# The end behind the last aggregation of a two-layer graph network: one shared step for all stages, or each stage written out

### Which function is being tuned?

```python
def _L0_gnn_ref(x, edge_row, edge_col, edge_vals, weight):
    msgs = x[edge_col] * edge_vals[:, None]
    agg = jax.ops.segment_sum(msgs, edge_row, num_segments=n)
    return agg @ weight
def _L1_gnn_ref(x, edge_attr, u, W1, b1, g1, be1, W2, b2, g2, be2, W3, b3, edge_index, batch):
    agg = jax.ops.segment_sum(edge_attr, edge_index[1], num_segments=n)
    h = jnp.concatenate([x, agg, u_exp], axis=1)
    h = _layer_norm(jax.nn.relu(h @ W1 + b1), g1, be1)
    h = _layer_norm(jax.nn.relu(h @ W2 + b2), g2, be2)
    return h @ W3 + b3
x = _layernorm(x + _L0_gnn_ref(x, src, dst, edge_weight, L0_gnn_weight), axis=-1)
x = _layernorm(x + _L1_gnn_ref(x, edge_attr_128, u, W1, b1, ..., edge_index, batch0), axis=-1)
```

### What does the change do?

The steps b = 25 to 28 are written out. Each stage k has its own semaphores for every link and its own PSUM bank, and every operation in them is issued for one stage alone; round r of the written part is step 25 + r. In each list the last tile's stage r comes early. In step 24 the normed rows and the result are written by VectorE (they were by ScalarE), the three transposes of round 0 stand in front of the last but one aggregation, and one-stage instructions replace those that covered several stages. The arithmetic is the same. The diff:

```diff
@@ -235,6 +235,8 @@
         sum_ps, hidden_ps = (banks[k][0:W, 0:2 * D].rearrange("p (s d) -> p s d", d=D) for k in (5, 6))
         layer_ps = [sum_ps[:, 0, :], hidden_ps[:, 0, :], hidden_ps[:, 1, :], sum_ps[:, 1, :]]
         turn_ps = banks[7][:, 0:(STAGES - 1) * W].rearrange("p (s w) -> p s w", w=W)
+        drain_turn_ps = [None] + [banks[k][:, 0:W] for k in (7, 6, 4)]
+        drain_ps = [banks[k][0:W, 0:D] for k in (5, 0, 1, 2)]
         row_ps = banks[6][0:SPLIT, 0:3 * D]
         gen1_ps, gen0_ps = banks[4], banks[5]
 
@@ -245,6 +247,9 @@
             layer_mm relu sums stats mean_var std rstd offset normed result turn_mm turned kept
             gen_turn gen_zeroed gen_in gen_x gen_dve gen_mm gen_step gen_own gen_own_mm gen_done step""".split()
         s = {n: sem(f"s_{n}") for n in names}
+        d_turn_mm, d_turned, d_mm, d_sums, d_stats, d_mean_var, d_std, d_rstd, d_normed = (
+            [sem(f"d_{n}{k}") for k in range(STAGES)]
+            for n in "turn_mm turned mm sums stats mean_var std rstd normed".split())
...
@@ -289,7 +294,7 @@
                 for k in range(FIRST, FIRST + RING):
                     step(turn * RING + k, k % RING)
 
-        def tile_steps(engine, step):
+        def tile_steps(engine, step, end=TILES + STAGES):
...
-            for b in range(TILES - 1, TILES + STAGES):
+            for b in range(TILES - 1, end):
                 at(b, b % 2, b)
 
...
@@ -627,7 +632,7 @@
                       .then_inc(s["std"], 1)
                 keep_adj(5)
                 keep_adj(6)
-                if new and hi > lo:
+                if new and hi > lo and not (isinstance(b, int) and b == TILES - 1):
 
...
-            tile_steps(act, tile)
+            tile_steps(act, tile, TILES)
+
+            def take_own(r):
+                if r == 0:
+                    act.wait_ge(s["layer_mm"], TILES - 1)
+                else:
+                    act.wait_ge(d_mm[1], r)
+                nc.scalar.activation(agg1_own[:], cols(agg1, TILES - 2 + r), ACT.Copy).then_inc(s["agg1_own"], 1)
+
+            def take_turned(k, r):
+                act.wait_ge(d_turn_mm[k], r + 1)
+                if r == 0:
+                    act.wait_ge(s["layer_mm"], TILES - 1)
+                else:
+                    act.wait_ge(d_mm[k], r)
+                if k == 1:
+                    i = nc.scalar.activation(turned[:, 0, :], drain_turn_ps[1], ACT.Copy)
+                else:
+                    gamma, beta = ((g1_sb, be1_sb), (g2_sb, be2_sb))[k - 2]
+                    i = nc.scalar.activation(turned[:, k - 1, :], drain_turn_ps[k], ACT.Identity, scale=gamma[:, 0:1],
+                                             bias=beta[:, 0:1])
+                i.then_inc(d_turned[k], 1)
+
+            def keep_normed(r):
+                if r == 0:
+                    act.wait_ge(s["normed"], TILES - 1)
+                else:
+                    act.wait_ge(d_normed[0], r)
+                nc.scalar.activation(x1_kept[:, TILES - 2 + r, :], normed[:, 0, :], ACT.Copy).then_inc(s["kept"], 1)
+
+            def relu(k, r):
+                act.wait_ge(d_mm[k], r + 1)
+                if r == 0:
+                    act.wait_ge(s["normed"], TILES - 1)
+                else:
+                    act.wait_ge(d_normed[k], r)
+                nc.scalar.activation(to_norm[:, k, :], drain_ps[k], ACT.Relu).then_inc(d_sums[k], 1)
+
+            def root(k, r):
+                act.wait_ge(d_mean_var[k], r + 1)
+                if r == 0:
+                    act.wait_ge(s["rstd"], TILES - 1)
+                else:
+                    act.wait_ge(d_rstd[k], r)
+                nc.scalar.activation(std[:, k:k + 1], mean_var[:, k, 1:2], ACT.Sqrt, bias=eps[:, 0:1]).then_inc(d_std[k], 1)
+
+            take_own(0)
+            take_turned(1, 0)
+            act.wait_ge(s["agg_mm"], BATCHES * TILES)
+            nc.scalar.activation(agg0_t[:], agg0_ps[(TILES - 1) % 2][:, 0:W], ACT.Copy, scale=1.0 / W_SCALE) \
+                .then_inc(s["agg0"], 1)
+            take_turned(2, 0)
+            take_turned(3, 0)
+            keep_normed(0)
+            relu(1, 0)
+            relu(2, 0)
+            root(0, 0)
+            take_own(1)
+
+            take_turned(1, 1)
+            for k in (1, 2, 3):
+                root(k, 0)
+            relu(1, 1)
+            take_turned(2, 1)
+            take_turned(3, 1)
+            root(1, 1)
+            keep_normed(1)
+            relu(2, 1)
+
+            take_turned(2, 2)
+            for k in (2, 3):
+                root(k, 1)
+            relu(2, 2)
+            take_turned(3, 2)
+            root(2, 2)
+
+            take_turned(3, 3)
+            root(3, 2)
+            root(3, 3)
         @block.vector
@@ -917,7 +1000,8 @@
             dve.wait_ge(s["x_in"], 16 * X_PARTS)
 
             def tile(b, p, new, lo, hi):
-                more = new and not (isinstance(b, int) and b == TILES - 1)
+                last = isinstance(b, int) and b == TILES - 1
+                more = new and not last
                 if more:
                     source_one_hot(b + 1)
                 if more:
@@ -956,25 +1040,104 @@
                     dve.wait_ge(s["std"], b)
                     nc.vector.reciprocal(rstd[:, lo:hi], std[:, lo:hi]).then_inc(s["rstd"], 1)
                     dve.wait_ge(s["rstd"], b)
-                    if new:
+                    if new and not last:
 
                         STT(offset[:, lo:hi], mean_var[:, lo:hi, 0], -1.0, rstd[:, lo:hi], ALU.mult, ALU.mult) \
                             .then_inc(s["offset"], 1)
-                    if not new and lo < STAGES - 1:
+                    if last:
 
                         dve.wait_ge(s["turn_mm"], b - 1)
-                        if lo <= 1:
-                            dve.wait_ge(s["kept"], b - 1)
-                        for k in range(lo, STAGES - 1):
+                        dve.wait_ge(s["kept"], b - 1)
+                        for k in range(STAGES - 1):
                             i = TS(normed[:, k, :], to_norm[:, k, :], mean_var[:, k, 0:1], rstd[:, k:k + 1],
                                    ALU.subtract, ALU.mult)
                         i.then_inc(s["normed"], 1)
-                    if hi == STAGES and not new:
-                        wait_count(dve, s_out[p], 8 * (b - STAGES - p))
-                        TS(result[p][:], to_norm[:, 3, :], mean_var[:, 3, 0:1], rstd[:, 3:4], ALU.subtract, ALU.mult) \
-                            .then_inc(s["result"], 1)
-
-            tile_steps(dve, tile)
+                        scale_result(b - STAGES)
+
+            def scale_result(t):
+                wait_count(dve, s_out[t % 2], 8 * (t - t % 2))
+                TS(result[t % 2][:], to_norm[:, 3, :], mean_var[:, 3, 0:1], rstd[:, 3:4], ALU.subtract, ALU.mult) \
+                    .then_inc(s["result"], 1)
+
+            tile_steps(dve, tile, TILES)
+
+            def add(k, r):
+                dve.wait_ge(d_mm[k], r + 1)
+                if r == 0:
+                    dve.wait_ge(s["normed"], TILES - 1)
+                    dve.wait_ge(s["result"], TILES - STAGES)
+                else:
+                    dve.wait_ge(s["result"], TILES - STAGES + r)
+                if k == 0:
+                    kept = x_sb[:, TILES - 1, :]
+                else:
+                    dve.wait_ge(s["kept"], TILES - STAGES + 1 + r)
+                    kept = x1_kept[:, TILES - STAGES + r, :]
+                TT(to_norm[:, k, :], drain_ps[k], kept, ALU.add).then_inc(d_sums[k], 1)
+
+            def moments(ks, r):
+                for k in ks:
+                    if r == 0:
+                        dve.wait_ge(s["mean_var"], TILES - 1)
+                    else:
+                        dve.wait_ge(d_mean_var[k], r)
+                    dve.wait_ge(d_sums[k], r + 1)
+                    nc.vector.bn_stats(stats[:, k, :], to_norm[:, k, :]).then_inc(d_stats[k], 1)
+
+            def combine(ks, r):
+                for k in ks:
+                    dve.wait_ge(d_stats[k], r + 1)
+                    if r == 0:
+                        dve.wait_ge(s["normed"], TILES - 1)
+                        dve.wait_ge(s["result"], TILES - STAGES)
+                    elif k < STAGES - 1:
+                        dve.wait_ge(d_normed[k], r)
+                    else:
+                        dve.wait_ge(s["result"], TILES - STAGES + r)
+                    nc.vector.bn_aggr(mean_var[:, k, :], stats[:, k, :]).then_inc(d_mean_var[k], 1)
+
+            def invert(ks, r):
+                for k in ks:
+                    dve.wait_ge(d_std[k], r + 1)
+                    nc.vector.reciprocal(rstd[:, k:k + 1], std[:, k:k + 1]).then_inc(d_rstd[k], 1)
+
+            def norm(ks, r):
+                for k in ks:
+                    dve.wait_ge(d_rstd[k], r + 1)
+                    if k == STAGES - 1:
+                        scale_result(TILES - STAGES + r)
+                        continue
```

(86 more changed lines are left out.)

### Where does the old version spend its time?

One profiled execution on the slowest core, in us unless ns is written; L12 is line 12 of the kernel. 1 busy time (PEld: TensorE's weight loads), 2 busy tenths in 40 slices (PEclk: granted clock), 3 DMA queues, 4 the chain that ended last, 5 costly groups with the idle time before them and its releaser, 6 DMA issues.

```text
span 467.4 us, 14613 instructions
## 1 busy us (share of the span) xinstructions
PE 405.8 (87%) x5423; PEld 359.9 (77%) x5423; DVE 389.8 (83%) x739; ACT 287.4 (61%) x854; POOL 45.9 (10%) x75
## 2 busy tenths in 40 slices
PE   0569878996978886999999999999999999999943
PEld 0336665664666655999999999999999999999932
DVE  2688989999889999999889888888989888987133
ACT  1355745876557762466677766767777766677721
POOL 5452000000000004950000000000000000000000
PEclk9998988999889998999999999999999999999965
DMA  5463689979456600000000000000000000000000
GB/s 126 139 205 114 200 209 299 267 209 310 114 196 206 204 0 3 1 1 1 2 7 12 7 7 7 7 7 7 7 11 8 7 7 7 7 7 7 8 12 16
DMA packets 31288, 34.74 MB, mean 74 GB/s; under 512 B 4566, under 2 KB 31232, under 8 KB 31232
## 3 DMA queue, kind: packets, MB, share of 16 engines
q1 hardware_dynamic: 28000, 33.63, 23.8%
q10 hardware_dynamic: 2400, 0.06, 0.3%
q0 software_dynamic: 832, 0.24, 0.3%
HBM read 32.33 MB, written 1.60 MB: 73 GB/s over the span
## 4 chain that ended last, share of the span: by engine, by line
PE 67%; DVE 25%; issue 4%; DMA 2%; ACT 1%; DVEq 0%; ACTq 0%
PE bank L1133 31%; PE bank L1123 16%; DVE arena L801 7%; PE bank L1050 6%; DVE arena L792 5%; DVE rank_all L787 3%; PE bank L1177 3%; PE bank L1021 3%; PE bank L1142 2%; DMA first_w<-in_edge_weight 2%; PE bank L1154 1%; PE bank L1175 1%; PE bank L1174 1%; PE bank L1172 1%; DVE in_set L753 1%
## 5 line engine op out<-in xcount | busy, mean ns | idle before, releaser
L1133 PE MATMUL bank<-arena,x_sb 125*128 125x125 f32 x1250 | 160.4, 279 | 0.0
L1133 PEld LDWEIGHTS bank<-arena,x_sb 125*128 125x128 f32 x1250 | 147.2, 192 | 2.7
L587 ACT ACTIVATE arena<-bank 125x500 f32<-125x500 f32 (+1 forms) x175 | 94.4, 546 | 69.0 <-PE bank L1123 37.1
L843 DVE TENSOR_TENSOR arena<-arena,records 128x3328 f16<-128x3328 f16 x50 | 95.3, 1908 | 0.0
L1123 PE MATMUL bank<-arena 128*128 128x125 f16 x1300 | 85.1, 220 | 3.6 <-DVE arena L843 3.6
L1123 PEld LDWEIGHTS bank<-arena 128*128 128x128 f16 x1300 | 79.6, 99 | 4.3 <-issue 3.7
L1068 PE MATMUL bank<-arena 128*32 128x128 f32 x1800 | 58.5, 287 | 0.0
L522 ACT ACTIVATE arena<-number,lo_now 128x32 f32<-128x32 f32 (+2 forms) x225 | 56.5, 334 | 0.8
L1068 PEld LDWEIGHTS bank<-arena 128*32 128x32 f32 x1800 | 51.0, 116 | 7.7 <-issue 6.9
L1050 PE MATMUL bank<-arena 128*128 128x104 f16 x450 | 28.7, 225 | 27.5 <-DVE arena L801 27.5
L838 DVE TENSOR_TENSOR arena<-records,node_no 128x3328 f16<-128x3328 f16 x25 | 48.4, 1936 | 3.9 <-issue 3.3
(11 more groups left out here) (145 smaller groups left out, 492.6 us busy)
## 6 DMA issues: line engine op xcount, KB each, us to landing
arena<-in_edge_attr SPq DMA_DIRECT2D x25, 1152.0 KB, 6.0
x_sb<-in_x SPq DMA_DIRECT2D x5, 312.5 KB
out<-result SPq DMA_DIRECT2D x25, 62.5 KB
src_rows<-in_src SPq DMA_DIRECT2D x24, 9.0 KB
w_rows<-in_edge_weight POOLq DMA_DIRECT2D x20, 9.0 KB, 3.2
dst_rows<-in_dst SPq DMA_DIRECT2D x18, 9.0 KB
dst_all<-in_dst SPq DMA_DIRECT2D x1, 207.5 KB
w_sb<-in_L_gnn_W SPq DMA_DIRECT2D x2, 64.0 KB
```

Of the source, the lines that this page charges most:

```text
L587: nc.scalar.activation(adj[k][:, 0:n], adj_ps[k][0:W, 0:n], ACT.Copy).then_inc(s["adj"], 1)
L843: TT(by_pairs(weighted[p][k]), by_pairs(src1h), from_records(b, 2 + k), ALU.mult).then_inc(s["weighted"], 1)
L1133: i = MM(agg0_ps[p][:, 0:W], x_sb[:, slot, :], adj[ORDER[p][q]][:, c * W:(c + 1) * W], start=(slot == 0), stop=(slot == TILES - 1))
```

### How long did it take before?

| what | before |
|---|---|
| time, median of 3 (us) | 467.88 (467.58 to 469.16) |
| time of the profiled execution (us) | 469.12 |
| its span (us) | 467.4 |
| TensorE matmul, VectorE, ScalarE busy, share of the span | 87%, 83%, 61% |
| chain that ended last: TensorE, VectorE, ScalarE | 67%, 25%, 1% |
| last aggregation matmul of the last tile ends (us) | 443.2 |

### What was predicted before the run?

TensorE was taken to bound the kernel before 443.20 us, with a 21.8 us chain of four rounds behind it. Savings of 2.0, 2.5 and 1.0 us sum to 5.5: 467.88 - 5.5 = 462.4 us, range 461.3 to 464.4.

### Did it help?

New time over old: 0.9882, so faster.

| | before | after |
|---|---|---|
| time, median (us) | 468.52 (467.58 to 469.32, 4 runs) | 462.44 (461.38 to 463.40, 4 runs) |
| span of the profiled execution (us) | 467.4 | 459.2 |
| VectorE, ScalarE busy, share of the span | 83%, 61% | 85%, 63% |
| last result written (us from the start) | 465.00 | 456.83 |

The ratio is 0.9882, with a 95% interval of 0.9853 to 0.9911: 5.5 us less, between 4.2 and 6.9. The sum of the prediction starts from the median of the first three runs before, 467.88 us; the fourth brings it to 468.52. One reading ahead of the prediction is too wide: on the page of the kernel before, TensorE is at 9 tenths in the 17th to the 38th of the 40 slices; ahead of them it is mostly at 5 to 8, and at 0 in the first.

The account below looks back on a forecast made before the run.

Parts of the forecast that it names:

- A round without older work: Round four holds the last tile alone at 3.74 us; the change was to bring the other rounds near that.
- The sizes by round: Rounds one to three: 6.17 to 4.2 us, 6.88 to 4.4, 5.01 to 4.0; round four stays at 3.74.
- the two turned copies (0.70 us): Round one: copies moved ahead of the last aggregation's end, as VectorE normalises in place of ScalarE; 0.70 us.
- the older tiles' addition and statistics: Round one: these still stand ahead of the last tile's link, within the round's estimated 4.2 us; no size of their own.
- the older tiles' roots, reciprocals and writes: Round two: three single ones overrun the wait for TensorE and ScalarE by about half a microsecond.
- An engine that stands in its list behind a late older link: In no named round: engines standing in order behind a late older link mainly make the range wide, 461.3 to 464.4 us.
- The other side, 470.2 us: Every round: VectorE's and ScalarE's lists become the limit, some 12 added waits of 0.2 us; chance of slower 0.02.

### Why was the prediction right?

The prediction was 462.4 us, by a sum of 5.5 us; the median after is 462.44, the ratio gives 5.5 us (4.2 to 6.9) and the traces 6.08. That the two times meet to 0.04 us is luck: the sum was taken from 467.88 us, the median before is now 468.52, and the medians differ by 6.08. The size and the mechanism are right, two of the steps are not.

A round is one of the four steps behind the last aggregation, counted from its first transpose, the first one from the aggregation's end. The traces are compared over one stretch, from the addition in step 24, which the change leaves as it was, to the end of the last result write: 27.61 us before and 21.53 after.

The main cause: behind the last aggregation the time is set by one dependent chain, the four stages of the last tile, and before the change the stages of three older tiles stood in the same groups, so that each link of that chain waited for them. Two measurements show it. In the kernel before, with its semaphores and banks as they were but the older tiles' work left out of the end, the stretch took 19.80 us in place of 27.61, of which about half a microsecond is TensorE's clock and not waiting (an estimate: the last tile's products of round two took 0.73 us there, mostly at the full clock, and 1.22 in the changed kernel at half). And in the changed kernel, where that work is done but stands for the most part behind the last tile's on every engine, it takes 21.53. The clock does not explain the gain: in rounds two to four it was 0.50 before and 0.50 to 0.52 after; in round one it was 0.82 and 1.00, but it fell only behind that round's last product, and the product of stage 0 took 0.22 and 0.23 us.

Point by point:

- *A round without older work costs 3.74 us, and the others come near it.* Right in the main. Rounds two to four went from 6.88, 5.01 and 3.74 us to 4.21, 3.85 and 3.67 us. But the rounds are not alike: with the older tiles' work left out of the kernel before they took 2.89, 3.48, 3.87 and 3.74 us.
- *The sizes by round, 2.0, 2.5 and 1.0 us less, nothing in the last.* All right within 0.2, and all a little low: measured were 2.18, 2.67, 1.16 and 0.07. Round one's figure is 6.17 - 3.68, less 0.31 for the three transposes that now stand ahead of the aggregation's end.
- *In round one the two turned copies (0.70 us) have moved ahead of the aggregation's end, since VectorE writes the normed rows earlier.* This step failed. The two copies start at 441.63 us, behind the aggregation's end at 441.42: in ScalarE's list they stand behind the copy of the aggregation itself. Only the third copy, of stage 1 (0.28 us at 440.13), moved ahead. The two left the chain because the stages signal apart and the products of stages 1 and 0 no longer wait for them. TensorE starts the product of stage 1 at 441.67, while they still run. With the early writes and the early transposes undone and all else kept, the kernel took 461.67 us, ratio 0.9889 against 0.9882 for the whole change, and 0.24 us more in the trace. The term was there, its cause was another.
- *In round one the older tiles' addition and statistics still stand ahead.* Right. The last tile's root ends at 443.85 us and its reciprocal starts at 444.51, behind them on VectorE; in the last round 0.04 us lie between the two, so this costs 0.62 us.
- *In round two the older tiles' roots, reciprocals and writes overrun the wait by half a microsecond.* Wrong in its place, and near in size by luck. VectorE's list did not overrun: its last write of an older tile ends at 447.29 us, the relu of the last tile at 447.36, and the statistics start at 447.46. What the last tile waited for there was ScalarE, whose list has the turned copies of two older tiles ahead of its root: the mean and variance were there at 447.97, the root started at 448.39; in the last round 0.04 us lie between the two, so this costs 0.38 us.
- *An engine that stands in its list behind a late older link* was named as the risk. It is the wait of 0.38 us in round two, and it costs something in round three: the last tile's product ends at 451.11 us, but ScalarE's relu starts only at 451.31, behind VectorE's write of an older row, which has to be read out before the relu overwrites it. With 0.62, 0.38 and 0.20 us the last tile still waits for older work for 1.2 us in all after the change.
- *The other side, 470.2 us: the added waits and small instructions make the lists the limit.* It did not come, but part of it is real. With all of the small instructions and separate signals, but the older tiles first in each phase, the kernel took 464.98 us, 2.07 below the kernel before (467.05). So what the small instructions and added waits cost was less than what came with them, even in the wrong order.

What the prediction had not split is how much the order gives and how much the rest of the change. With separate signals and banks, small instructions and the early part, in the wrong order, 2.30 of the 6.08 us stay, most of it in round one (1.41). The order gives the other 3.78, most of it in round two (2.20). To be first in each group is not the order that counts: with the last tile first in each phase the kernel took 465.55 us. What counts is that the last tile's transpose, product, statistics, mean, root, reciprocal and write follow each other with no older group between. It has to hold on all engines at once: with TensorE alone going by phases 3.37 us of the gain went, with VectorE and ScalarE alone 4.25, and with all of them 3.25.

What stays open: how the 2.30 us divide between the semaphores, the banks, the smaller instructions and the early part (0.24 us of the trace in the order of the change). The Trainium skill says that two engines may not use one PSUM bank on the same 32 partitions at once (PSUM — Partial Sum Buffer, PSUM bank collisions raise a hardware error); no run here shows it.

### What carries over to other kernels?

Where a pipeline runs out, the time is the last item's own chain. An end like that can be written out: give each stage its own signal, and put the last item's whole chain, not each of its links, ahead of the older items' work; measure one item alone first (here 13.98 us for four rounds, 21.8 with the others in the groups, 15.4 after) to know what there is to win. Change the order on all engines together: lists that disagree wait for each other, and one or two engines left in phases took 3.4 to 4.3 of 6.1 us away, as much as all three in phases (3.25) or more. After that, look for what still stands ahead of the last item in each engine's list; here that was 1.2 us.

### What did the runs show of the hardware?

- Several small instructions take longer than one for all columns. Four roots apart took 0.85 us where one instruction for four columns took 0.30, and four reciprocals apart 0.72 us against 0.18; a root of one column takes 0.29 as well. That is 1.1 us more of busy time for the two links, but the reciprocals run beside the roots: from the first root's start to the last reciprocal's end it is 1.05 us (444.87 to 445.92, older tiles first) against 0.51 (447.91 to 448.42, before), 0.54 more. The kernel that paid it in the wrong order was still 2.07 us faster than the kernel before.
- TensorE did not get its clock back in a round in which it was busy nearly all the time. In the second round after the change it was busy for 4.13 of 4.21 us by the records, and its granted clock was 0.52 in that round and 0.50 in the next, so at 1.2 GHz. In the first round, at 1.00, it had been busy for 1.61 of 3.68 us; before the aggregation's end, where it had worked without a gap, it had been 1.00 too.
